# Turning the row maxima of four query tiles with one transpose and copying them to the query stack in four pieces

## The chip, the cores and the metric

The kernel runs on one core of a Trainium2 chip. The metric is device time in microseconds (us), the median of several runs. Engines are named as the profile names them: PE is TensorE (PEld its weight loads), DVE VectorE, ACT ScalarE, POOL GpSimd, SP the queue that starts most transfers. PSUM, the memory that PE writes, is called `ps` here; its eight banks are numbered by constants such as `M_`.

## What is computed

A layer of cross-attention followed by a mixture of experts, for 4 batches of 512 tokens of width 128:

```python
x = x + _L0_xattn_ref(_layernorm(x), ctx_1024, ctx_1024, ..., mask_SxS2_ik0)   # 16 heads of 8, 154 keys
x = x + _L0_ffn_ref(_layernorm(x), ...)                                        # top 2 of 16 experts + a shared FFN
...
scores = jnp.einsum('bhqd,bhkd->bhqk', q, k) / jnp.sqrt(jnp.float32(D_K))
scores = jnp.where(mask == 0, jnp.float32(-jnp.inf), scores)
attn = jax.nn.softmax(scores, axis=-1)
out = jnp.einsum('bhqk,bhkd->bhqd', attn, v)
...
logits = xf @ Wg
_, topi = jax.lax.top_k(logits, K)
gates = jax.nn.softmax(jnp.where(mask, logits, -jnp.inf), axis=-1)
```

The softmax subtracts a maximum of its row, so each query needs one number per head. The experts need, for each token, its rank among the tokens that picked the same expert.

## The kernel before

**Units.** The attention runs in 16 units: 4 batches (`b`) times 4 groups of heads (`g`, four heads each). A unit `m` has four query tiles of 128 rows (`q`, QT = 4). Its work on PE: keys and queries are projected (`keys`, `queries`; the helper `split_mm` at L1152 to L1154), scores with queries in the partitions are made in four steps of two tiles by two heads (`score_rows`, L1206 and L1208), and DVE takes their negated row maxima into `mpad` (`row_max`, L595). `turn_max` (L1220) turns `mpad` with four transposes into PSUM bank `M_`, one for each query tile, so that a maximum stands beside its query in the partitions 96 and up. ACT takes these 32 rows to the same partitions of the query stack `qs` (`q_max_rows`, L1008). The stack is an operand of the scores that the softmax uses (`scores`, L1234 and L1236, with the keys in the partitions, five tiles `t` a unit), so the maximum is subtracted inside the product. ACT takes exponents of each tile (`exponent`, L1015), and `weighted` (L1246, L1250) multiplies them with the values.

**Order.** Nothing is scheduled by a program: each engine's instructions stand in the order of its own `batch` function, and semaphores hold them together. Around the change, PE's `batch` has, for unit `g` of a batch: `scores(b, g, 4)`, `score_rows(b, g+1, 3)`, `queries(b, g+2)`, `turn_max(b, g+1)`, `weighted(b, g, 0)`, `turn_out` (L1264), `scores(b, g+1, 0)`, `scores(b, g+1, 1)`, `weighted(b, g, 1 to 4)`. ACT's has `exponent(b, g, 3)`, `q_hi(b, g+2)` (L1002, a part of the queries just made), `q_max_rows(b, g+1)`, `exponent(b, g, 4)`, and then the next unit's exponents. Two waits of `scores` matter here:

```python
reach(pe, exp_done, b, 20, n - 1)        # n = 5 * m + t: the exponents of tile n - 2 are taken, its bank is free
...
if t == 0:
    reach(pe, qmax_done, b, 4, m + 1)    # the maxima are in the query stack
```

So tile 0 of a unit waits for ACT's copy of the maxima, and tile 1 for the last exponents of the unit before, which on ACT stand behind that copy.

**Ranks.** `rank_rows(b)` (L1295 to L1303) counts picks before a token with small bf16 products into the same bank `M_`: four with ones that sum all tiles, one with a strict triangle, and three more with ones. It runs once a batch.

After the attention (about 161 us into the span) come the shared feed-forward and then the experts, in 47 blocks.

Of the kernel before, what the change touches and what calls it, by code (L numbers as in the profile page):

```python
# [17 lines left out]
ACT = mybir.ActivationFunctionType  # L18
# [7 lines left out]
P = 128  # L26
B, S, D = 4, 512, 128
NH, DK = 16, 8
SK = 154
SKP = 160  # L30
SKM = SK + 2
NG, HG = 4, 4
NE, H = 16, 256
NX = 18
NT = B * S // P
QT = S // P
# [69 lines left out]
def reach(eng, sem, i, per, k):  # L106

    if isinstance(i, int) and i * per + k <= 0:
        return
    eng.wait_ge(sem, i * per + k)  # L110
# [18 lines left out]
def build(nc, x, ctx_t, wq, wk, wv, wo, mask_q, mask_k, bias_cols, bv_rows, bo_rows, bs_rows, wg,  # L129
          w_shared, w_up, w_down, consts, out):  # L130
    stack = ExitStack()
    with stack:
        def sb(name, shape, dt=F32):
            return stack.enter_context(nc.sbuf_tensor(name, shape, dt))
# [36 lines left out]
        up_b, one_b = sb("up_b", [P, P], BF16), sb("one_b", [P, P], BF16)  # L171
# [7 lines left out]
        def sa(name, shape, dt=F32):  # L179
            return attention.enter_context(nc.sbuf_tensor(name, shape, dt))  # L180
# [6 lines left out]
        wk_hi, wk_lo = sa("wk_hi", [P, NG * P], F32R), sa("wk_lo", [P, NG * P], F32R)  # L187
        wv_hi, wv_lo = sa("wv_hi", [P, D], F32R), sa("wv_lo", [P, D], F32R)
        mbq, mbk = sa("mbq", [P, NG]), sa("mbk", [P, NG])
        mpad = sa("mpad", [P, 2, QT, P])  # L190
        vx, vl = sa("vx", [P, NH, 32]), sa("vl", [P, NG, HG, 32])

        c_hi, c_lo = sa("c_hi", [P, CW], F32R), sa("c_lo", [P, CW], F32R)
# [4 lines left out]
        q_part, qs = sa("q_part", [P, 2, S], F32R), sa("qs", [P, NG, S], F32R)  # L198
# [26 lines left out]
        ps = stack.enter_context(nc.psum_tensor("ps", [P, 8, 512], F32))  # L225

        Q_, M_, KS_, ST_, O_, T_ = 0, 1, 2, 4, 6, 7
# [31 lines left out]
        ident = cst[:, C_ID:C_ID + P]  # L259
# [97 lines left out]
        def _(dve):  # L357
# [157 lines left out]
                dve.tensor_tensor(x_lo[:, c * S:(c + 1) * S], ps[:, T_, :],  # L515
                                  x_hi[:, c * S:(c + 1) * S].bitcast(F32), ALU.subtract).then_inc(xlo_done, 1)

            low = 96 + HG
            dve.memset(mpad[:, :, :, 0:low], 0.0)
            for i in range(2):  # L520
                dve.memset(mpad[:, i, :, low + SK - P:low + SK - P + 1], MASKED)
            dve.memset(mpad[:, :, :, low + SK - P + 1:P], 0.0)
            for v, first in ((cum, 0), (nb, 1), (thr, P)):
                dve.memset(v[:, 0, :], float(first))
            dve.memset(mq_b[:, :, SK:SKM], MASKED / 2)
# [64 lines left out]
            def row_max(b, m, step):  # L590

                a = step % 2
                for i in range(2):
                    reach(dve, smax_mm, b, 32, 8 * m + 2 * step + i + 1)
                    dve.tensor_reduce(mpad[:, m % 2, step // 2 * 2 + i, 96 + 2 * a:98 + 2 * a],  # L595
                                      ps[:, KS_ + i, 0:2 * SKM].rearrange("p (c k) -> p c k", c=2),
                                      AX.X, ALU.max, negate=True).then_inc(max_done, 1)

# [30 lines left out]
            def batch(b):  # L629
                last = b == B - 1  # L630
                for g in range(NG):
# [5 lines left out]
                    if next1:  # L637
                        row_max(b, g + 1, 1)
# [4 lines left out]
                    if next1:  # L643
                        row_max(b, g + 1, 2)
                    if g == 0 and b >= 2:
                        slots(b - 2, 0)
                    if next1:
                        row_max(b, g + 1, 3)
# [78 lines left out]
            last = B - 1  # L727
# [227 lines left out]
        def _(act):  # L955
# [49 lines left out]
            def q_max_rows(b, m):  # L1005

                reach(act, mt_mm, b, 4, m + 1)
                act.activation(qs[96:128, m % 4, :], ps[96:128, M_, :], ACT.Copy).then_inc(qmax_done, 1)  # L1008

            def exponent(b, g, t):  # L1010

# [22 lines left out]
            def batch(b):  # L1034
                last = b == B - 1
                for g in range(NG):
# [25 lines left out]
                    if next1:  # L1062
                        q_max_rows(b, g + 1)
# [16 lines left out]
            def mask_rows():  # L1080

                act.wait_ge(consts_done, 1)
                low = 96 + HG
                for i in range(2):
                    act.activation(mpad[:, i, :, low:low + SK - P], mq_b[:, :, P:SK], ACT.Copy).then_inc(mpad_done, 1)

# [62 lines left out]
        def _(pe):  # L1149
# [61 lines left out]
            def turn_max(b, m):  # L1211
                reach(pe, max_done, b, 32, 8 * m + 8)
                reach(pe, qmax_done, b, 4, m)
                reach(pe, v_done, b, 1, m // 4 + 1)
                if m % 4 == 0:
                    reach(pe, lg_done, b, 1, m // 4 - 1)
                if m % 4 == 1:
                    reach(pe, rank_read, b, 1, m // 4 - 1)
                for q in range(QT):
                    last = pe.transpose(ps[:, M_, P * q:P * q + P], mpad[:, m % 2, q, :], ident)  # L1220
                last.then_inc(mt_mm, 1)

            def scores(b, m, t):

# [64 lines left out]
            def rank_rows(b):  # L1289

                pe.wait_ge(routing_set, 6)
                pe.wait_ge(sel_done, b + 1)
                picks = sel[:, QT * b:QT * b + QT, :]
                for t in range(QT):
                    pe.matmul(ps[:, M_, QT * NE:QT * NE + NE], one_b[:, :], picks[:, t, :], start=t == 0,  # L1295
                              stop=t == QT - 1, skip_group_check=True)
                pe.matmul(ps[:, M_, 0:QT * NE], up_b[:, :], picks.rearrange("p t e -> p (t e)"), start=True, stop=True,
                          skip_group_check=True)
                for t in range(QT - 1):
                    n = QT - 1 - t  # L1300
                    last = pe.matmul(ps[:, M_, NE * (t + 1):QT * NE].rearrange("p (a e) -> p a e", e=NE), one_b[:, :],
                                     picks[:, t:t + 1, :].to_broadcast([P, n, NE]), start=False, stop=True,
                                     skip_group_check=True)  # L1303
                last.then_inc(rank_mm, 1)

            def turn_batch(b, nb):
# [317 lines left out]
```

## Time and profile before

| | |
|---|---|
| device time, median of 3 runs | 286.8 us (286.78 to 287.54) |
| profiled execution, span from first to last instruction | 285.2 us |
| PE busy | 260.6 us, 91% |
| DVE busy | 205.1 us, 72% |
| ACT busy | 149.6 us, 52% |
| mean granted TensorE clock | 0.984 of full speed |

No device time is listed for the profiled execution by itself; its span is 1.6 us under the median of the runs. Matmuls overlap and their ends are modelled, so a busy PE can still be waiting between two starts; where a wait matters, the start times in the timeline and the idle times in brackets are the ones to read. A line of the timeline reads: start (us), length (us), engine, line of the kernel, operation, output <- inputs, shapes, count, and in brackets how long the engine was idle before it and what ended that.

### The profile page before, as it was taken

To read this page: it belongs to the slowest core of one execution; us is meant where nothing else is said; L and a number is where in the kernel's file an instruction comes from. 1 tells how busy PE (TensorE), PEld (TensorE's weight loads), DVE (VectorE), ACT (ScalarE), POOL (GpSimd) and SP (SyncE) were. 2 spreads that over 40 slices of the span, in tenths; PEclk is the share of its full clock that TensorE was granted. 3 is DMA by queue.
4 is the path that set the end of the run, shared out by engine and by line. 5 is a ranking of instruction groups with operands and counts; after the bars stand their busy time and mean duration, and the time that the engine had idled before them with its cause. 6 is when DMAs were issued, how large, how long until landed. Compare 5 with 4: busy or idle time off the path is not lost.

```text
span 285.2 us, 5905 instructions
## 1 busy us (share of the span) xinstructions
PE 260.6 (91%) x1741; PEld 199.8 (70%) x1753; DVE 205.1 (72%) x724; ACT 149.6 (52%) x316; POOL 147.4 (52%) x244
## 2 busy tenths in 40 slices
PE   7889899999899998999998989999999999999930
PEld 7754556556565665665645568898999999999920
DVE  2888566676857878878786598954377877887782
ACT  2545787665666657665665644313155545555500
POOL 3485725665334433458740744673046666666660
PEclk9999999999999999999999999999999999999985
DMA  6999980939893000001100110117846959788366
GB/s 199 385 359 396 404 328 3 110 40 116 239 391 144 1 2 0 0 3 37 39 2 0 47 32 19 58 47 213 236 122 208 296 161 280 259 227 267 72 244 221
DMA packets 28494, 44.25 MB, mean 155 GB/s; under 512 B 2752, under 2 KB 16064, under 8 KB 28464
## 3 DMA queue, kind: packets, MB, share of 16 engines
q1 hardware_dynamic: 21808, 36.57, 38.5%
q0 software_dynamic: 6656, 7.31, 11.9%
q8 instruction: 15, 0.25, 0.3%
q14 instruction: 15, 0.12, 0.1%
HBM read 27.05 MB, written 14.73 MB: 146 GB/s over the span
## 4 chain that ended last, share of the span: by engine, by line
PE 79%; DVE 10%; DMA 4%; issue 3%; ACT 2%; POOL 2%; POOLq 0%; DVEq 0%; SPq 0%; ACTq 0%
PE ps L1490 7%; PE ps L1496 7%; PE ps L1507 7%; PE ps L1208 7%; PE ps L1236 7%; PE ps L1250 6%; PE ps L1419 5%; PE ps L1246 4%; DVE mpad L595 4%; PE ps L1152 4%; PE ps L1206 4%; PE ps L1154 4%; PE ps L1153 4%; PE ps L1220 3%; PE ps L1264 2%
## 5 line engine op out<-in xcount | busy, mean ns | idle before, releaser
L595 DVE TENSOR_REDUCE mpad<-ps 128x2 f32<-128x312 f32 x128 | 55.7, 476 | 23.7 <-PE ps L1208 23.2
L950 POOL DMA_INDIRECT result_rows<-yo,dest x47 | 45.1, 959 | 36.1 <-DVE yo L797 35.5
L823 POOL TENSOR_SCALAR ks<-k_stack,cst 128x160 fp32r<-128x160 f32 x64 | 30.0, 483 | 52.7 <-DVE k_stack L567 52.6
L1015 ACT ACTIVATE pf<-ps 128x512 f32<-128x512 f32 x80 | 46.3, 598 | 14.0 <-PE ps L1250 10.7
L877 POOL DMA_INDIRECT slot_rows<-xr,slot x32 | 31.3, 979 | 22.8 <-issue 22.1
L1208 PE MATMUL ps<-ks,qs 96*128 96x312 f32 x128 | 40.9, 381 | 0.7 <-DVE mpad L595 0.4
L1236 PE MATMUL ps<-qs,ks 128*128 128x512 f32 x64 | 32.9, 517 | 0.5 <-ACT pf L1015 0.5
L1139 ACT ACTIVATE e_s<-ps,wu 128x128 f32<-128x128 f32 x62 | 19.4, 364 | 21.8 <-PE ps L1490 21.8
L1507 PE MATMUL ps<-wd,e_h 128*128 (+1 forms) x188 | 28.6, 276 | 0.6 <-DVE yo L797 0.6
L1208 PEld LDWEIGHTS ps<-ks,qs 96*128 96x128 f32 x128 | 24.1, 193 | 5.5 <-issue 2.9
L1507 PEld LDWEIGHTS ps<-wd,e_h 128*128 128x128 f32 x188 | 24.7, 192 | 0.8 <-issue 0.8
L785 DVE SCALAR_TENSOR_TENSOR e_h<-ps,wu,e_s 128x128 f32<-128x128 f32 x62 | 19.0, 346 | 8.4 <-PE ps L1496 7.7
L1206 PE MATMUL ps<-mq_b,identb 128*128 128x312 bf16 x64 | 19.1, 305 | 4.4 <-DVE mpad L595 3.8
L1206 PEld LDWEIGHTS ps<-mq_b,identb 128*128 128x128 bf16 x64 | 6.1, 96 | 23.1 <-issue 20.1
L1002 ACT ACTIVATE q_part<-ps,mbq,cst 128x512 fp32r<-128x512 f32 x15 | 11.7, 778 | 20.0 <-PE ps L1154 20.0
L1106 ACT ACTIVATE f_s<-ps,vec 128x512 f32<-128x512 f32 x16 | 11.0, 688 | 18.0 <-PE ps L1154 18.0
L1490 PE MATMUL ps<-x_t,wu 128*128 128x128 f32 x124 | 18.9, 275 | 0.0
L1496 PE MATMUL ps<-x_t,wu 128*128 128x128 f32 x124 | 18.9, 275 | 0.0
L1250 PE MATMUL ps<-pf,vx 128*32 128x512 f32 x128 | 17.0, 605 | 0.0
L1246 PE MATMUL ps<-pf,vl 128*128 128x512 f32 x32 | 16.4, 593 | 0.0
L1496 PEld LDWEIGHTS ps<-x_t,wu 128*128 128x128 f32 x124 | 16.3, 192 | 0.0
L1490 PEld LDWEIGHTS ps<-x_t,wu 128*128 128x128 f32 x124 | 16.3, 192 | 0.0
(195 smaller groups left out, 593.3 us busy)
## 6 DMA issues: line engine op xcount, KB each, us to landing
wu<-w_biased SPq DMA_DIRECT2D x31, 322.0 KB, 4.7
wr<-w_up SPq DMA_DIRECT2D x1, 5152.0 KB, 25.3
w_biased<-wr SPq DMA_DIRECT2D x1, 5152.0 KB, 16.7
slot_rows<-zero SPq DMA_DIRECT2D x1, 3120.0 KB, 27.3
xg<-slot_rows SPq DMA_DIRECT2D x12, 260.0 KB
wd<-w_down SPq DMA_DIRECT2D x1, 2048.0 KB, 12.3
xo<-result_rows SPq DMA_DIRECT2D x3, 512.0 KB, 5.0
xs<-bor POOLq DMA_DIRECT2D x1, 1024.0 KB, 11.3
```

What stands on the lines that cost most here:

```text
L595: dve.tensor_reduce(mpad[:, m % 2, step // 2 * 2 + i, 96 + 2 * a:98 + 2 * a], ps[:, KS_ + i, 0:2 * SKM].rearrange("p (c k) -> p c k", c=2) ...
L823: pool.tensor_scalar(ks[:, HG * (m % 4) + j, :], k_stack[:, m % 2, :], cst[:, C_SELM + j:C_SELM + j + 1], cst[:, C_SELO + j:C_SELO + j + 1 ...
L877: pool.indirect_dma_start(out=slot_dram[:, :], out_offset=bass.IndirectOffsetOnAxis(ap=slot[:, k, t:t + 1], axis=0), in_=xr[k][:, t, :], i ...
L950: pool.indirect_dma_start(out=result_dram[:, :], out_offset=bass.IndirectOffsetOnAxis(ap=dest[:, n:n + 1], axis=0), in_=yo[:, n % RO, :], ...
L1015: act.activation(pf[:, n % RP, :], ps[:, ST_ + n % 2, :], ACT.Exp, scale=DK ** -0.5).then_inc(exp_done, 1)
L1206: pe.matmul(o, identb[:, :], mq_b[:, q:q + 1, :].to_broadcast([P, 2, SKM]), start=True, stop=False, skip_group_check=True)
L1208: pe.matmul(o, qs[0:96, m % 4, P * q:P * q + P], ks[0:96, h:h + 2, 0:SKM], start=False, stop=True, skip_group_check=True).then_inc(smax_mm, 1)
L1236: pe.matmul(o, lhs, qs[:, g, :], start=t == 0, stop=True, skip_group_check=True).then_inc(st_mm, 1)
L1250: last = pe.matmul(ps[32 * j:32 * j + 32, O_, :], vx[:, HG * g + j, :], pf[:, n % RP, :], start=False, stop=True, skip_group_check=True)
L1490: last = pe.matmul(ps[:, A_ + n % 2, P * c:P * c + P], weights[:, P * c:P * c + P], rows, start=True, stop=True)
L1496: last = pe.matmul(ps[:, B_ + n % 2, P * c:P * c + P], weights[:, H + P * c:H + P * c + P], rows, start=True, stop=True)
L1507: last = pe.matmul(o, e_h[:, n % RH, P * c:P * c + P], wd[:, bass.ds(e, 1), D * c:D * c + D].rearrange("p a n -> p (a n)"), start=c == 0, ...
```

## The change

`mpad` is made 32 columns wide for a query tile in place of 128, so that one transpose of its 4 x 32 columns turns the maxima of all four tiles. They then stand in four groups of 32 partitions of `M_`, one for each tile, and ACT takes each group to the partitions 96 to 127 of the query stack with a copy of its own (32 partitions by 128 columns), where one copy (32 by 512) did all. In `rank_rows` the eight products become five: the four with ones are made wider and take over what the three later ones did, and the triangle comes last.

```diff
--- before.py
+++ after.py
@@ -187,7 +187,7 @@
         wk_hi, wk_lo = sa("wk_hi", [P, NG * P], F32R), sa("wk_lo", [P, NG * P], F32R)
         wv_hi, wv_lo = sa("wv_hi", [P, D], F32R), sa("wv_lo", [P, D], F32R)
         mbq, mbk = sa("mbq", [P, NG]), sa("mbk", [P, NG])
-        mpad = sa("mpad", [P, 2, QT, P])
+        mpad = sa("mpad", [P, 2, QT, 32])
         vx, vl = sa("vx", [P, NH, 32]), sa("vl", [P, NG, HG, 32])
 
         c_hi, c_lo = sa("c_hi", [P, CW], F32R), sa("c_lo", [P, CW], F32R)
@@ -515,11 +515,11 @@
                 dve.tensor_tensor(x_lo[:, c * S:(c + 1) * S], ps[:, T_, :],
                                   x_hi[:, c * S:(c + 1) * S].bitcast(F32), ALU.subtract).then_inc(xlo_done, 1)
 
-            low = 96 + HG
+            low = HG
             dve.memset(mpad[:, :, :, 0:low], 0.0)
             for i in range(2):
                 dve.memset(mpad[:, i, :, low + SK - P:low + SK - P + 1], MASKED)
-            dve.memset(mpad[:, :, :, low + SK - P + 1:P], 0.0)
+            dve.memset(mpad[:, :, :, low + SK - P + 1:32], 0.0)
             for v, first in ((cum, 0), (nb, 1), (thr, P)):
                 dve.memset(v[:, 0, :], float(first))
             dve.memset(mq_b[:, :, SK:SKM], MASKED / 2)
@@ -592,7 +592,7 @@
                 a = step % 2
                 for i in range(2):
                     reach(dve, smax_mm, b, 32, 8 * m + 2 * step + i + 1)
-                    dve.tensor_reduce(mpad[:, m % 2, step // 2 * 2 + i, 96 + 2 * a:98 + 2 * a],
+                    dve.tensor_reduce(mpad[:, m % 2, step // 2 * 2 + i, 2 * a:2 * a + 2],
                                       ps[:, KS_ + i, 0:2 * SKM].rearrange("p (c k) -> p c k", c=2),
                                       AX.X, ALU.max, negate=True).then_inc(max_done, 1)
 
@@ -1005,7 +1005,9 @@
             def q_max_rows(b, m):
 
                 reach(act, mt_mm, b, 4, m + 1)
-                act.activation(qs[96:128, m % 4, :], ps[96:128, M_, :], ACT.Copy).then_inc(qmax_done, 1)
+                for q in range(QT):
+                    last = act.activation(qs[96:128, m % 4, P * q:P * q + P], ps[32 * q:32 * q + 32, M_, 0:P], ACT.Copy)
+                last.then_inc(qmax_done, 1)
 
             def exponent(b, g, t):
 
@@ -1080,7 +1082,7 @@
             def mask_rows():
 
                 act.wait_ge(consts_done, 1)
-                low = 96 + HG
+                low = HG
                 for i in range(2):
                     act.activation(mpad[:, i, :, low:low + SK - P], mq_b[:, :, P:SK], ACT.Copy).then_inc(mpad_done, 1)
 
@@ -1216,9 +1218,7 @@
                     reach(pe, lg_done, b, 1, m // 4 - 1)
                 if m % 4 == 1:
                     reach(pe, rank_read, b, 1, m // 4 - 1)
-                for q in range(QT):
-                    last = pe.transpose(ps[:, M_, P * q:P * q + P], mpad[:, m % 2, q, :], ident)
-                last.then_inc(mt_mm, 1)
+                pe.transpose(ps[:, M_, 0:P], mpad[:, m % 2, :, :].rearrange("p q c -> p (q c)"), ident).then_inc(mt_mm, 1)
 
             def scores(b, m, t):
 
@@ -1292,15 +1292,11 @@
                 pe.wait_ge(sel_done, b + 1)
                 picks = sel[:, QT * b:QT * b + QT, :]
                 for t in range(QT):
-                    pe.matmul(ps[:, M_, QT * NE:QT * NE + NE], one_b[:, :], picks[:, t, :], start=t == 0,
-                              stop=t == QT - 1, skip_group_check=True)
-                pe.matmul(ps[:, M_, 0:QT * NE], up_b[:, :], picks.rearrange("p t e -> p (t e)"), start=True, stop=True,
-                          skip_group_check=True)
-                for t in range(QT - 1):
-                    n = QT - 1 - t
-                    last = pe.matmul(ps[:, M_, NE * (t + 1):QT * NE].rearrange("p (a e) -> p a e", e=NE), one_b[:, :],
-                                     picks[:, t:t + 1, :].to_broadcast([P, n, NE]), start=False, stop=True,
-                                     skip_group_check=True)
+                    pe.matmul(ps[:, M_, NE * (t + 1):QT * NE + NE].rearrange("p (a e) -> p a e", e=NE), one_b[:, :],
+                              picks[:, t:t + 1, :].to_broadcast([P, QT - t, NE]), start=t == 0, stop=False,
+                              skip_group_check=True)
+                last = pe.matmul(ps[:, M_, 0:QT * NE], up_b[:, :], picks.rearrange("p t e -> p (t e)"), start=False,
+                                 stop=True, skip_group_check=True)
                 last.then_inc(rank_mm, 1)
 
             def turn_batch(b, nb):
```

The order of ACT in the middle of a batch, before (L1002 is the part of the queries, L1008 the copy of the maxima, L1015 the exponents, L996 a part of the keys, L1027 the outputs):

```order
L1015 ACTIVATE pf<-ps 128x512 x2
L1002 ACTIVATE q_part<-ps,mbq,cst 128x512
L1008 ACTIVATE qs<-ps 32x512
L1015 ACTIVATE pf<-ps 128x512 x3
L996 ACTIVATE k_part<-ps,mbk,cst 128x160
L1027 ACTIVATE o_s<-ps 128x512
```

and with the change (lines below L1008 have moved by two):

```order
L1017 ACTIVATE pf<-ps 128x512 x2
L1002 ACTIVATE q_part<-ps,mbq,cst 128x512
L1009 ACTIVATE qs<-ps 32x128 x4
L1017 ACTIVATE pf<-ps 128x512 x3
L996 ACTIVATE k_part<-ps,mbk,cst 128x160
L1029 ACTIVATE o_s<-ps 128x512
```

Four copies stand where one stood, ahead of the same exponents; nothing else of ACT has another place.

PE around `turn_max` (L1220) of a middle unit, before:

```order
L1154 MATMUL ps<-x_hi,wq_lo 128x512
L1220 MATMUL ps<-cst,mpad 128x128 x4
L1246 MATMUL ps<-pf,vl 128x512
L1264 MATMUL ps<-cst,o_s 128x128 x4
L1236 MATMUL ps<-qs,ksl 128x512
L1234 MATMUL ps<-mk_b,identb 128x512
L1236 MATMUL ps<-qs,ks 128x512
```

and with the change, where the four transposes are one and the rest follows as it did:

```order
L1156 MATMUL ps<-x_hi,wq_lo 128x512
L1221 MATMUL ps<-cst,mpad 128x128
L1246 MATMUL ps<-pf,vl 128x512
L1264 MATMUL ps<-cst,o_s 128x128 x4
L1236 MATMUL ps<-qs,ksl 128x512
L1234 MATMUL ps<-mk_b,identb 128x512
L1236 MATMUL ps<-qs,ks 128x512
```

PE around `rank_rows`, before:

```order
L1208 MATMUL ps<-ks,qs 128x312 x2
L1295 MATMUL ps<-sel,one_b 128x16 x4
L1297 MATMUL ps<-sel,up_b 128x64
L1301 MATMUL ps<-sel,one_b 128x48
L1301 MATMUL ps<-sel,one_b 128x32
L1301 MATMUL ps<-sel,one_b 128x16
L1236 MATMUL ps<-qs,ks 128x512
```

and with the change, five products with the triangle behind the ones:

```order
L1210 MATMUL ps<-ks,qs 128x312 x2
L1295 MATMUL ps<-sel,one_b 128x64
L1295 MATMUL ps<-sel,one_b 128x48
L1295 MATMUL ps<-sel,one_b 128x32
L1295 MATMUL ps<-sel,one_b 128x16
L1298 MATMUL ps<-sel,up_b 128x64
L1236 MATMUL ps<-qs,ks 128x512
```

## Rows read from the trace of the kernel before

**Rows 1.** Stretches: busy us by engine with instruction counts, then clock, DMA share, GB/s.

```profile
107.00:143.40 36.40, 35.24 (x207) 22.08 (x210) 29.47 (x107) 22.59 (x41) 22.00 (x44) 1.00 0.05 16
143.40:161.00 17.60, 15.24 (x90) 8.52 (x96) 12.57 (x58) 11.13 (x20) 5.24 (x10) 1.00 0.02 8
```

**Rows 2.** The page, part 4: the chain that ended last, by engine and by line.

```profile
PE 79%; DVE 10%; DMA 4%; issue 3%; ACT 2%; POOL 2%; POOLq 0%; DVEq 0%; SPq 0%; ACTq 0%
PE ps L1490 7%; PE ps L1496 7%; PE ps L1507 7%; PE ps L1208 7%; PE ps L1236 7%; PE ps L1250 6%; PE ps L1419 5%; PE ps L1246 4%; DVE mpad L595 4%; PE ps L1152 4%; PE ps L1206 4%; PE ps L1154 4%; PE ps L1153 4%; PE ps L1220 3%; PE ps L1264 2%
```

**Rows 3.** Who waited for whom, whole span: total us, times, longest us.

```profile
DVE mpad L595 <- PE ps L1208: 23.2, 37, 1.6
...
PEld ps L1234 <- ACT pf L1015: 3.4, 14, 0.4
```

**Rows 4.** Timeline of ACT in one middle unit.

```profile
134.26 0.78 ACT L1002 ACTIVATE q_part<-ps,mbq,cst 128x512 fp32r<-128x512 f32 x1 [1.42 <-PE ps L1154]
135.06 0.59 ACT L1008 ACTIVATE qs<-ps 32x512 fp32r<-32x512 f32 x1
135.68 0.60 ACT L1015 ACTIVATE pf<-ps 128x512 f32<-128x512 f32 x1
```

**Rows 5.** Timeline of PE in the same unit.

```profile
133.82 0.40 PE L1154 MATMUL ps<-x_hi,wq_lo 128*128 128x512 f32 x1
134.22 0.66 PE L1220 MATMUL ps<-cst,mpad 128*128 128x128 f32 x4
134.72 1.02 PE L1246 MATMUL ps<-pf,vl 128*128 128x512 f32 x2
...
135.93 0.47 PE L1236 MATMUL ps<-qs,ksl 128*128 128x512 f32 x1
```

**Rows 6.** Timeline of PEld: first, same and last of the fourteen units that wait.

```profile
27.61 0.10 PEld L1234 LDWEIGHTS ps<-mk_b,identb 128*128 128x128 bf16 x1 [0.42 <-ACT pf L1015]
...
136.32 0.10 PEld L1234 LDWEIGHTS ps<-mk_b,identb 128*128 128x128 bf16 x1 [0.23 <-ACT pf L1015]
...
145.52 0.10 PEld L1234 LDWEIGHTS ps<-mk_b,identb 128*128 128x128 bf16 x1 [0.16 <-ACT pf L1015]
```

**Rows 7.** Groups by line and shape: count, busy us, mean ns, idle before.

```profile
L1002 ACT ACTIVATE q_part<-ps,mbq,cst 128x512 fp32r<-128x512 f32 x15 | 11.7, 778 | 20.0 <-PE ps L1154 20.0
...
L1220 PE MATMUL ps<-cst,mpad 128*128 128x128 f32 x64 | 10.5, 286 | 2.0 <-issue 0.8 <-DVE mpad L595 0.7
...
L1139 ACT ACTIVATE e_s<-ps,wr 128x128 f32<-128x128 f32 x32 | 10.0, 365 | 11.4 <-PE ps L1490 11.4
...
L1008 ACT ACTIVATE qs<-ps 32x512 fp32r<-32x512 f32 x16 | 9.4, 591 | 2.7 <-PE ps L1220 2.4
...
L996 ACT ACTIVATE k_part<-ps,mbk,cst 128x160 fp32r<-128x160 f32 x16 | 7.8, 485 | 13.9 <-PE ps L1154 13.9
```

**Rows 8.** Timeline of ACT: two neighbouring copies of 128 partitions, early in the kernel.

```profile
11.41 0.30 ACT L1093 ACTIVATE wv_hi<-wv_raw 128x128 fp32r<-128x128 f32 x1
11.61 0.20 ACT L1093 ACTIVATE wg_hl<-wg_s 128x16 fp32r<-128x16 f32 x1
```

**Rows 9.** Timeline of ACT: the copy of the maxima in the first and the last unit.

```profile
19.18 0.59 ACT L1008 ACTIVATE qs<-ps 32x512 fp32r<-32x512 f32 x1 [1.00 <-PE ps L1220]
...
153.21 0.59 ACT L1008 ACTIVATE qs<-ps 32x512 fp32r<-32x512 f32 x1 [1.40 <-PE ps L1220]
153.82 0.60 ACT L1015 ACTIVATE pf<-ps 128x512 f32<-128x512 f32 x1
```

**Rows 10.** Timeline of PE around the rank products of one batch.

```profile
131.02 0.26 PE L1295 MATMUL ps<-sel,one_b 128*128 128x16 bf16 x4
...
131.24 0.48 PE L1236 MATMUL ps<-qs,ks 128*128 128x512 f32 x1
```

**Rows 11.** Timeline of DVE at the start.

```profile
0.97 0.72 DVE L519 MEMSET mpad<- 128x800 f32 x1 [0.97 <-PEq L1617]
...
5.39 0.87 DVE L364 BATCH_NORM_STATS2 bn<-xs 128x6 f32<-128x128 f32 x4 [3.57 <-DMA xs<-x]
```

## The prediction

> **What bounds the kernel now.** I read the stretches first [rows 1]: in the middle of the attention PE is busy 35.24 of 36.40 us, at a granted clock of 1.00 (the upper level, 2.4 GHz), ACT only 22.59. The chain that ended last says the same [rows 2]: 79% of the span is PE's, 3% of it (some 8.6 us) the transposes of L1220, while ACT has 2%. A reader could stop here: three of four transposes go, so three quarters of 8.6 us, 6.4 us, come off. But the ends of matmuls are modelled, and a chain that follows a busy PE doesn't show a wait between two starts. So the waits come next [rows 3]: the weight load of L1234 waited for exponents of ACT (L1015) 14 times, 3.4 us in all. That is tile 1 of a unit, which needs the last exponents of the unit before. Its place is in the timelines of one middle unit. On ACT [rows 4], L1002 starts at 134.26, 0.04 us behind the end of L1154 on PE (133.82 + 0.40) [rows 5]; the copy L1008 follows at 135.06, the exponents at 135.68, and they end at 136.28. On PE's load row [rows 6] L1234 starts at 136.32, 0.04 us later, after an idle time of 0.23. The first of the fourteen units idles 0.42 us there and the last 0.16. So in these units the path runs from the queries' last product (L1154) through three ACT instructions in a row, L1002, L1008 and L1015, to L1234. It doesn't pass through the transposes: they run beside L1002 (134.22 to 134.88, L1002 ending at 135.04), and PE then has L1246 and L1264 to do before it needs the maxima at 135.93. The two units left are the first and the last, where L1008 waits for the transposes themselves, 1.00 and 1.40 us [rows 9].
>
> **The change part by part.**
>
> *Transposes.* 48 of 64 go. Four take 0.50 us from the first start to the next product's (134.22 to 134.72) [rows 5], so three fewer free 0.38 us of PE a unit. In the fourteen units this is worth nothing: PE comes 0.38 us earlier to L1236 and L1234 and waits that much longer for ACT, which had already let it wait. Were that cover gone, it would be worth 16 x 0.38 = 6.0 us. In the first and the last unit the copies start when the transposes end. Four show 0.66 us, one some 0.29 [rows 5, 7], so they start about 0.35 us sooner.
>
> *Copies.* One copy of 32 x 512 (0.59 us) becomes four of 32 x 128. The trace has none of that shape. The slope comes from two forms of one kind: L996 with 160 columns takes 485 ns and L1002 with 512 takes 778 [rows 7], which is 293 / 352 = 0.83 ns for a column. A copy of 128 columns is 384 columns shorter than L1008's 591 ns: 591 - 320 = 271 ns. What decides is whether neighbours overlap. Copies of 128 partitions do: one of 0.30 us starts at 11.41, the next at 11.61, 0.10 before its end [rows 8]. The copy of the maxima doesn't: L1002 ends at 135.04 and it starts at 135.06, it ends at 135.65 and the exponents start at 135.68 [rows 4]; at 153.80 and 153.82 it is the same [rows 9]. It is the one instruction of ACT here that works on 32 partitions from 96 up. The new copies also write there and read from 0, 32, 64 and 96. They are nearer to L1008 than to rows 8, so I take no overlap, with the gap of about 0.025 us: 4 x 0.27 + 3 x 0.025 - 0.59 = **0.56 us more for a unit**.
>
> The Trainium skill (ScalarE: Activation LUTs, section What ACT_TABLE_LOAD costs) says that an ACTIVATE with immediate scale and bias takes 186 ns plus 0.833 ns for a column and that neighbours overlap by about 93 ns. By that page the four would add an estimated 4 x 0.20 - 0.52 = 0.28 us to a unit, 3.9 us in fourteen. The trace agrees with its slope and its length (613 ns estimated, 591 measured), but shows no overlap around L1008.
>
> *Bounds of a copy.* Below: with the overlap of 0.10 us between the four alone, 4 x 0.27 - 3 x 0.10 - 0.59 = 0.19 us more; with it at their two outer neighbours as well (0.10 and the gap of 0.025 each), 0.06 us less than before. Above: L1139, which takes 128 columns from PSUM with a bias per partition, has 365 ns [rows 7]; four of these are 4 x 0.365 + 3 x 0.025 - 0.59 = 0.95 us more, room for whatever reading from other partitions costs.
>
> *Who waits.* Behind the copies on ACT stand the exponents of tile 4, then the next unit's. Behind L1234 on PE stands all the rest of the unit. Nothing takes the delay back: DVE waits 23.2 us, 37 times, for L1208 [rows 3], so the row maxima follow PE's starts, and the next queries follow the maxima. So each of fourteen units becomes longer by what its copies add: 14 x 0.56 = **7.8 us**. In the first and the last unit the copies add 0.56 and start 0.35 sooner: 2 x 0.21 = **0.4 us**.
>
> *Ranks.* Eight products take 0.22 us from the first start to the next product (131.02 to 131.24) [rows 10], 0.028 each; three fewer in 4 batches are 0.34 us at most, and nothing where PE then waits anyway. I take **-0.1 us**. The wider products have 64 columns at most, no more than the triangle had.
>
> *Clearing `mpad`.* DVE's 0.72 us at the start shrinks, but DVE then waits 3.57 us for the input [rows 11]: nothing, and 0.7 us at most were that load earlier. No transfer is added or moved past another; SP and POOL issue what they did.
>
> *Sum.* 7.8 + 0.4 - 0.1 = 8.1 us. The profiled span would go from 285.2 to 293.3, and the median, 1.6 us above that span now, from 286.8 to **294.9 us**.
>
> **The rivals.** (0.3%, or 0.9 us, is about what a measurement of this kernel can tell from no change.)
>
> *The four copies overlap one another* though not their neighbours. For: all four have one shape and write the same partitions, and rows 8 show that neighbours of one shape overlap. Against: each reads from another group of partitions, and no row of that kind overlaps. It adds 0.19 us a unit: 14 x 0.19 - 2 x 0.16 - 0.1 = 2.2 us, **289.0 us**. The Trainium skill's rule on overlap (the page and section named above) would have it so between the four, and this trace denies it only around L1008.
>
> *Copies from other partitions are dearer*, 0.365 us each: 14 x 0.95 + 2 x 0.60 - 0.1 = 14.4 us, **301.2 us**. Nothing in the trace speaks for it but that no copy there crosses partitions.
>
> *Nothing measurable*: the four overlap one another and one of their two neighbours, 0.19 - 0.13 = 0.06 us a unit: 14 x 0.06 - 2 x 0.29 - 0.1 = 0.2 us, **287.0 us**.
>
> *Faster*: all overlap, as rows 8 would have it everywhere. Place: ACT between L1002 and the exponents. Price: -0.06 us a unit, 14 x -0.06 - 2 x 0.41 - 0.1 = -1.8 us, **285.0 us**. It decides from a step of 0.15 us from copy to copy, since four steps then equal the 0.62 us from L1008 to L1015 now. Only below that does any of the 6.0 us of PE come through. Against it stand the gaps around L1008.
>
> **How the numbers follow.** No overlap 0.60, the four overlap 0.22, dearer 0.05, nothing measurable 0.06, faster 0.07. The forecast is the first, 294.9 us; its own range, with copies of 0.25 to 0.29 us and the gap (0.49 to 0.65 us a unit), is 293.8 to 296.3. The range that leaves out no more than 0.18 takes in the second case with half a microsecond below it for its size: 288.5 to 296.5. The first three cases are slower by over 0.3%: 0.87; same 0.06; faster 0.07.
>
> **What would show it.** In the profile of the changed kernel the starts of the four copies should stand some 0.30 us apart, and the exponents behind them start 1.18 us after the first copy, not 0.62. The idle time of PEld before L1234, 0.16 to 0.42 now, should be about 0.56 + 0.38 = 0.9 us longer, still ended by ACT. A unit should be 0.56 us longer from one turn of the maxima to the next, and the stages after the attention as long as before. If the step is about 0.17 us, the second case holds; under 0.15, the faster one. The chain of reasons is wrong, not only a size, if the copies are long and the unit isn't longer (then something took the delay back), or if L1234 is released by PE's own work.

## The result and the profile after

The changed kernel takes 294.2 us (median of 4 runs, 293.84 to 294.72) against 286.8 us before, a ratio of 1.0257 with a 95% interval of 1.024 to 1.0273: 7.4 us slower. The profiled execution took 294.11 us, its span is 292.3 us (285.2 before, so 7.1 more), and its mean granted clock 0.986. The forecast was 294.9.

The page of the changed kernel: busy times (part 1) and the chain that ended last, by engine (part 4).

```profile
PE 261.4 (89%) x1693; PEld 196.1 (67%) x1693; DVE 204.8 (70%) x724; ACT 157.1 (54%) x364; POOL 147.6 (50%) x244
...
PE 68%; ACT 11%; DVE 9%; issue 6%; DMA 3%; POOL 2%; POOLq 0%; DVEq 0%; ACTq 0%; SPq 0%
```

ACT was 2% of the chain [rows 2] and is 11%, PE fell from 79% to 68%: in the attention the chain now goes through ACT's row of instructions. The timeline of ACT in the unit of [rows 4], 6.2 us later in the span:

```profile
140.43 0.78 ACT L1002 ACTIVATE q_part<-ps,mbq,cst 128x512 fp32r<-128x512 f32 x1 [1.41 <-PE ps L1156]
141.24 1.10 ACT L1009 ACTIVATE qs<-ps 32x128 fp32r<-32x128 f32 x4
142.37 1.18 ACT L1017 ACTIVATE pf<-ps 128x512 f32<-128x512 f32 x2
```

From the first copy to the exponents it is 142.37 - 141.24 = 1.13 us, where it was 0.62 [rows 4]: 0.51 us more. The chain of the unit before shows the four copies apart (start, length, what):

```profile
131.40 0.29 ACT q_part L1002
131.69 0.51 issue
132.20 0.27 ACT qs L1009
132.47 0.01 issue
132.48 0.17 ACT qs L1009
132.65 0.11 issue
132.76 0.27 ACT qs L1009
133.03 0.01 issue
133.04 0.27 ACT qs L1009
133.31 0.03 issue
133.33 0.61 ACT pf L1017
133.94 0.05 issue
133.99 0.39 PE ps L1234
```

They start at 132.20, 132.48, 132.76 and 133.04, 0.28 us apart, and one lasts 0.268 us (median of 64, none under 0.265; where the chain prints a shorter piece with "issue" behind it, as at 132.48, the copy's own row is the whole length), so each begins only when the one before it has ended. PE and its weight loads in the unit of [rows 5, 6]:

```profile
140.41 0.33 PE L1221 MATMUL ps<-cst,mpad 128*128 128x128 f32 x1
140.77 1.10 PE L1246 MATMUL ps<-pf,vl 128*128 128x512 f32 x2
...
142.44 0.47 PE L1236 MATMUL ps<-qs,ksl 128*128 128x512 f32 x1
143.02 0.39 PE L1234 MATMUL ps<-mk_b,identb 128*128 128x512 bf16 x1
```

```profile
140.74 0.30 PEld L1246 LDWEIGHTS ps<-pf,vl 128*128 128x128 f32 x2 [0.19 <-issue]
...
142.41 0.19 PEld L1236 LDWEIGHTS ps<-qs,ksl 128*128 128x128 f32 x1 [0.34 <-issue]
143.01 0.10 PEld L1234 LDWEIGHTS ps<-mk_b,identb 128*128 128x128 bf16 x1 [0.42 <-ACT pf L1017]
```

From the turn to tile 1's load it is 143.01 - 140.41 = 2.60 us, before 136.32 - 134.22 = 2.10: the 0.51 us of the copies, less 0.01. The turn of the maxima comes 9.12 us after that of the unit before (140.41 after 131.29); before it was 8.58 (134.22 after 125.64). The last turn is at 159.60, before at 152.51, which is the whole 7.1 us of the span: 0.18 us more from the first turn to the second, then 0.43 to 0.53 us in each stretch. From the last turn to the end it is 132.7 us in both, so the stages behind the attention stayed as they were.

Three waits of the changed kernel, whole span (total us, times, longest us):

```profile
DVE mpad L595 <- PE ps L1210: 32.9, 42, 2.4
...
PEld ps L1236 <- issue: 7.9, 14, 1.7
...
PEld ps L1234 <- ACT pf L1017: 6.3, 15, 0.4
```

DVE waits 9.7 us longer for PE's scores than in [rows 3]. It follows PE's starts and takes nothing of the delay back.

### The profile page after: what moved, and what is told of

Same layout as the page of the kernel before. It is cut to its first block, busy times and chain, and to the rows that moved or that the text cites. A ratio compares the mean times of both kernels' runs of the same rounds, so it can differ in the third digit from the quotient of the medians.

```text
span 292.3 us, 5845 instructions
## 1 busy us (share of the span) xinstructions
PE 261.4 (89%) x1693; PEld 196.1 (67%) x1693; DVE 204.8 (70%) x724; ACT 157.1 (54%) x364; POOL 147.6 (50%) x244
## 4 chain that ended last, share of the span: by engine, by line
PE 68%; ACT 11%; DVE 9%; issue 6%; DMA 3%; POOL 2%; POOLq 0%; DVEq 0%; ACTq 0%; SPq 0%
PE ps L1486 7%; PE ps L1492 7%; PE ps L1503 7%; PE ps L1210 7%; PE ps L1250 5%; ACT qs L1009 5%; PE ps L1415 5%; PE ps L1236 4%; PE ps L1156 4%; PE ps L1154 4%; PE ps L1155 4%; PE ps L1208 4%; ACT pf L1017 3%; PE ps L1234 3%; DVE mpad L595 3%
## 5 line engine op out<-in xcount | busy, mean ns | idle before, releaser
L1017 ACT ACTIVATE pf<-ps 128x512 f32<-128x512 f32 x80 | 46.2, 598 | 14.0 <-PE ps L1250 12.3
L1236 PE MATMUL ps<-qs,ks 128*128 128x512 f32 x64 | 32.9, 516 | 0.5 <-ACT pf L1017 0.5
L1002 ACT ACTIVATE q_part<-ps,mbq,cst 128x512 fp32r<-128x512 f32 x15 | 11.7, 778 | 19.9 <-PE ps L1156 19.9
L1009 ACT ACTIVATE qs<-ps 32x128 fp32r<-32x128 f32 x64 | 17.1, 268 | 2.7 <-PE ps L1221 1.7
L1246 PE MATMUL ps<-pf,vl 128*128 128x512 f32 x32 | 17.4, 625 | 0.0
L1492 PEld LDWEIGHTS ps<-x_t,wu 128*128 128x128 f32 x124 | 16.3, 192 | 0.0
```

Source lines behind the costliest of these rows:

```text
L1009: last = act.activation(qs[96:128, m % 4, P * q:P * q + P], ps[32 * q:32 * q + 32, M_, 0:P], ACT.Copy)
L1017: act.activation(pf[:, n % RP, :], ps[:, ST_ + n % 2, :], ACT.Exp, scale=DK ** -0.5).then_inc(exp_done, 1)
L1236: pe.matmul(o, lhs, qs[:, g, :], start=t == 0, stop=True, skip_group_check=True).then_inc(st_mm, 1)
L1492: last = pe.matmul(ps[:, B_ + n % 2, P * c:P * c + P], weights[:, H + P * c:H + P * c + P], rows, start=True, stop=True)
```

## The experiments

Each ratio stands to the kernel before, run on the same chip. The first group asks what made the copies long: their number, reading from other partitions, or something in their order.

**Four copies without the crossing.** The kernel before, with its four transposes; only the copy is split, and each piece reads and writes the partitions 96 to 127.

```diff
-                act.activation(qs[96:128, m % 4, :], ps[96:128, M_, :], ACT.Copy).then_inc(qmax_done, 1)
+                for q in range(QT):
+                    last = act.activation(qs[96:128, m % 4, P * q:P * q + P], ps[96:128, M_, P * q:P * q + P], ACT.Copy)
+                last.then_inc(qmax_done, 1)
```

> The kernel before with its four transposes, and the copy alone split in four, each from the partitions 96 to 127 that the one copy read. If it is the number of copies on ACT's path that costs (no overlap, 0.28 us from one start to the next, 1.13 us in place of 0.62), every one of 16 units is 0.51 us longer: 8.2 us, 295.0 us. If it is the reading from other partitions that keeps the copies from overlapping, these four overlap by 0.10 us each, a unit is 0.2 us longer, and the time is 290.0 us.

Measured: 289.41 us, ratio 1.0081 [1.0057, 1.0105]. ACT in a middle unit:

```profile
136.26 0.78 ACT L1002 ACTIVATE q_part<-ps,mbq,cst 128x512 fp32r<-128x512 f32 x1 [1.41 <-PE ps L1156]
137.06 0.76 ACT L1009 ACTIVATE qs<-ps 32x128 fp32r<-32x128 f32 x4
137.85 1.22 ACT L1017 ACTIVATE pf<-ps 128x512 f32<-128x512 f32 x2
```

The four take 0.76 us and one 0.260 (median), so they start (0.76 - 0.26) / 3 = 0.167 us apart and overlap by 0.09. To their neighbours of 128 partitions the gap is as before (0.02 and 0.03). First copy to exponents is 0.79 us, 0.17 more than before, and 16 x 0.17 = 2.7 us is near the measured 2.5. So copies on 32 partitions from 96 up do overlap one another, and their number alone is a third of the loss. The overlap is the one that the Trainium skill states (ScalarE: Activation LUTs, section What ACT_TABLE_LOAD costs: neighbours overlap by about 93 ns); here 0.260 - 0.167 = 0.093 us.

**The same crossing four times.** The changed kernel, but all four copies read the partitions 0 to 31. It leaves out the maxima of tiles 1 to 3, which get those of tile 0.

```diff
-                    last = act.activation(qs[96:128, m % 4, P * q:P * q + P], ps[32 * q:32 * q + 32, M_, 0:P], ACT.Copy)
+                    last = act.activation(qs[96:128, m % 4, P * q:P * q + P], ps[0:32, M_, 0:P], ACT.Copy)
```

> The changed kernel with its four copies all reading partitions 0 to 31, so that the maxima of tile 0 serve all four tiles and those of the other three are left out of the computation. The copies still write to other partitions than they read. If a change of the partitions read from one copy to the next keeps them apart, these have 0.167 us from start to start as the four in place had, 0.79 us from the first copy to the exponents, and the time is 286.9 + 14 x 0.17 - 2 x 0.18 - 0.1 = 288.8 us. If the crossing itself keeps them apart, the step stays 0.278 us and the time 294.2 us.

Measured: 289.18 us, ratio 1.0083 [1.0059, 1.0107].

```profile
135.74 0.78 ACT L1002 ACTIVATE q_part<-ps,mbq,cst 128x512 fp32r<-128x512 f32 x1 [1.42 <-PE ps L1156]
136.54 0.74 ACT L1009 ACTIVATE qs<-ps 32x128 fp32r<-32x128 f32 x4
137.31 1.18 ACT L1017 ACTIVATE pf<-ps 128x512 f32<-128x512 f32 x2
```

Every one of these copies crosses from 0 to 96 and they overlap all the same: (0.74 - 0.253) / 3 = 0.16 us apart, each 0.253 us long. With the count of instructions, their shapes and everything else as in the changed kernel, 5.0 us of the 7.4 are gone. The overlap is lost when one copy reads other partitions than the one before it, not by crossing: in the changed kernel the fourth copy, from 96 to 96, doesn't cross and doesn't overlap either. Nor is it that one piece of data is read four times, since the four flat copies read four different pieces. At the two outer ends, 136.52 to 136.54 and 137.28 to 137.31, it is lost here too, though L1002, the copies and L1017 all read from partition 0 up: there the partitions written change (from 0, from 96, from 0), and their number.

For VectorE the Trainium skill has a rule of this kind (VectorE: DVE Perf Modes, section Two Vector instructions with no wait between them): an instruction starts only when the earlier ones have finished if its input or its output starts in another group of 32 partitions than the last one in that memory. Every overlap and every gap of ACT around these copies is as that rule would have it, in the two kernels above, in the changed one and in [rows 4, 8]. That ACT follows it beyond these pairs isn't shown.

**One turn, one copy.** The changed kernel with one copy of 32 x 512 that reads tile 0's maxima four times (those of tiles 1 to 3 are left out).

```diff
-                for q in range(QT):
-                    last = act.activation(qs[96:128, m % 4, P * q:P * q + P], ps[32 * q:32 * q + 32, M_, 0:P], ACT.Copy)
-                last.then_inc(qmax_done, 1)
+                act.activation(qs[96:128, m % 4, :].rearrange("p (q c) -> p q c", q=QT),
+                               ps[0:32, M_, 0:P].unsqueeze(1).to_broadcast([32, QT, P]), ACT.Copy).then_inc(qmax_done, 1)
```

> The changed kernel with one transpose and one copy of 512 columns: it reads the maxima of query tile 0 four times, from partitions 0 to 31, so the maxima of the other three tiles are left out of the computation. If the transposes lie beside ACT's work in fourteen units, as predicted, only the first and the last unit gain 0.35 us each and the ranks 0.1: 286.0 us. If PE's transposes are on the path and the copies only hid that, 16 x 0.38 us come off: 280.7 us. A copy from other partitions that is dearer than one of the same 512 columns in place would show as over 0.59 us.

Measured: 286.17 us, ratio 0.9966 [0.9949, 0.9984]. So 48 transposes fewer, the ranks and the smaller `mpad` together give some 1.0 us, and most of that isn't in the fourteen units. Weight loads of a middle unit (turn, tile 0, tile 1):

```profile
133.69 0.14 PEld L1220 LDWEIGHTS ps<-cst,mpad 128*128 128x128 f32 x1 [0.45 <-DVE mpad L595]
...
135.16 0.19 PEld L1235 LDWEIGHTS ps<-qs,ksl 128*128 128x128 f32 x1
135.77 0.10 PEld L1233 LDWEIGHTS ps<-mk_b,identb 128*128 128x128 bf16 x1 [0.42 <-ACT pf L1016]
```

```profile
134.51 0.58 ACT L1008 ACTIVATE qs<-ps 32x512 fp32r<-32x512 f32 x1
```

Tile 0 starts 0.2 us sooner behind the turn (1.47 us; before 135.91 - 134.22 = 1.69), and tile 1 waits for the exponents 0.42 us instead of 0.23: 2.08 us behind the turn, 2.10 before. ACT sets that time, and the transposes lay beside it. From the first turn to the second it is 6.62 us, before 6.95: there the 0.33 us come through. In the last unit tile 1 comes 0.2 us sooner (1.81 us behind the turn, before 2.02). The crossing copy lasts 0.58 us, L1008 0.59 [rows 4], so crossing costs nothing.

By the ratios the change comes apart like this: one turn with one copy takes 1.0 us off, four copies with one source put 3.4 us on, and the overlap that is lost when each reads another group puts 5.0 us more on, 7.4 in all.

**The ranks alone.** The kernel before with the five products of `rank_rows`.

```diff
...
-                    pe.matmul(ps[:, M_, QT * NE:QT * NE + NE], one_b[:, :], picks[:, t, :], start=t == 0,
...
+                    pe.matmul(ps[:, M_, NE * (t + 1):QT * NE + NE].rearrange("p (a e) -> p a e", e=NE), one_b[:, :],
...
```

> The kernel before with the five rank products alone. Three products of some 0.025 us fewer in each of 4 batches, partly beside waits: 286.5 us, between 286.4 and 286.8. A rival by which the ranks carry part of the change's time gives over 287.5 us.

Measured: 286.77 us, ratio 0.9983 [0.9972, 0.9994]: 0.2 to 0.8 us by the interval. The profiles show less: both spans are 285.2 us, and from the first turn to the last it is 134.0 us in both. More than the 0.1 us of the forecast isn't shown.

The second group asks how much ACT's place in the path is worth, and whether the change pays once ACT is out of the way. The edit is the place of two calls in ACT's order.

**Exponents ahead, in the kernel before.** `exponent(b, g, 4)` goes ahead of the query part and the copy.

```diff
                     exponent(b, g, 3)
...
+                    exponent(b, g, 4)
                     if next2:
                         q_hi(b, g + 2)
                     if next1:
                         q_max_rows(b, g + 1)
-                    exponent(b, g, 4)
```

> The kernel before with ACT's exponents of tile 4 moved ahead of the queries' part (L1002) and the copy of the maxima, into the time when ACT waits for the queries. If the path runs L1002, copy, exponents, L1234, the exponents leave it and the 3.4 us that L1234 waits in fourteen units come off, less what PE then meets: 283.7 us, between 283.2 and 284.8. If that wait only shows beside PE's own work (modelled ends of matmuls), nothing changes: 286.8 us.

Measured: 285.89 us, ratio 0.9961 [0.9946, 0.9977], faster, but by 1.1 us where 3.1 were expected.

```profile
133.29 0.42 PEld L1220 LDWEIGHTS ps<-cst,mpad 128*128 128x128 f32 x4 [0.45 <-DVE mpad L595]
...
134.97 0.19 PEld L1236 LDWEIGHTS ps<-qs,ksl 128*128 128x128 f32 x1
135.31 0.10 PEld L1234 LDWEIGHTS ps<-mk_b,identb 128*128 128x128 bf16 x1
```

No exponent is waited for any more, yet L1234 still comes 0.34 us after tile 0's load and 2.02 us after the turn (2.10 before). The load before it ended at 135.16, so 0.15 us of the gap is PE's own pace, not a wait. The 0.23 us in [rows 6] held 0.08 us of slack. Over the units L1234 comes up to 0.27 us sooner behind the turn, 1.2 us in all, and that is about what came. In four of the fourteen units, the third of each batch, it comes no sooner: there the kernel before already has it at PE's own 2.03 us, as in the last of [rows 6] (145.52 - 143.49).

**Exponents ahead, in the changed kernel.** The same move.

> The changed kernel with the exponents of tile 4 ahead of the queries' part and the four copies. L1234 then waits for the copies by way of tile 0 alone: some 2.34 us from the turn of the maxima to L1234, where it was 2.60 (and 2.10 before the change). 14 x 0.26 us come off: 290.5 us. If the four copies had cost only because the exponents stood behind them, the time would come back to that of the kernel before, 286.9 us or less.

Measured: 290.24 us, ratio 1.0113 [1.0096, 1.013]: 3.9 us under the changed kernel, 3.4 above the one before.

```profile
139.43 0.19 PEld L1236 LDWEIGHTS ps<-qs,ksl 128*128 128x128 f32 x1 [0.50 <-issue]
139.76 0.10 PEld L1234 LDWEIGHTS ps<-mk_b,identb 128*128 128x128 bf16 x1 [0.15 <-issue]
```

The turn starts at 137.42, so tile 1 follows it by 2.34 us instead of 2.60. Now tile 0 is what waits, for the copies themselves (138.25 + 1.10 = 139.35 in ACT's row). The new copies hold PE even without an exponent behind them.

**Copies ahead of the query part too**, in the kernel before and in the changed one:

```diff
                     exponent(b, g, 3)
...
+                    exponent(b, g, 4)
+                    if next1:
+                        q_max_rows(b, g + 1)
                     if next2:
                         q_hi(b, g + 2)
-                    if next1:
-                        q_max_rows(b, g + 1)
-                    exponent(b, g, 4)
```

> The kernel before the change with both moves. Its one copy was not late with the exponents moved alone (tile 0 1.71 us behind the turn, as in the kernel before), so PE's own products bound the unit and this is the time of that run, 285.9 us, between 285.5 and 286.3. If the copy was what tile 0 waited for, the time falls by up to 0.2 us a unit, to 283 us.

> As the run before, with the copies ahead of the queries' part as well: they start 0.36 us behind the turn and end 1.13 us later, tile 0 follows at some 1.53 us and L1234 at 1.84, 0.26 us sooner than in the kernel before the change: 286.9 - 14 x 0.26 + 0.2 = 283.5 us. If PE or the later query stack (DVE's part of it comes 1.1 us later) bounds the unit, the time is 286 us or more.

Measured: 291.78 us (1.0178 [1.0146, 1.0211]) and 292.28 us (1.0162 [1.0125, 1.0199]). The first missed by 6 us; of the second's two cases the slow one holds, PE or the later query stack. One wait of the first, whole span, and then DVE and PE in one unit of the last batch (its turn starts at 138.31):

```profile
DVE qs L574 <- ACT q_part L1002: 15.3, 12, 2.3
```

```profile
140.49 0.75 DVE L574 SCALAR_TENSOR_TENSOR qs<-ps,vec,q_part 128x512 fp32r<-128x512 f32 x1 [1.36 <-ACT q_part L1002]
...
143.45 0.87 DVE L595 TENSOR_REDUCE mpad<-ps 128x2 f32<-128x312 f32 x2
```

```profile
144.08 0.71 PE L1208 MATMUL ps<-ks,qs 96*128 96x312 f32 x2 [0.70 <-DVE mpad L595]
```

ACT's part of the queries now comes after the copy. DVE's L574 needs it and DVE works in order: it waited 3.1 us for that part before, now 15.3. The row maxima stand behind it with ten small instructions between. They start 5.14 us after the turn here, 4.31 in the same unit of the kernel before, and PE's next scores wait 0.70 us for them: the unit is 10.11 us long, not 9.27. In the third and fourth batch four units lose 0.5 to 0.9 us each and one 0.35; those of the second batch are no longer than before. Part of the loss is clock: the changed order leaves PE idle for 2.03 us ahead of a step of scores (the line below), and the windows then show (us, busy time of PE, PEld, DVE, ACT, POOL, granted clock, DMA share, GB/s):

```profile
32.98 0.29 PE L1206 MATMUL ps<-mq_b,identb 128*128 128x312 bf16 x1 [2.03 <-DVE mpad L595]
```

```profile
31.00:35.00 4.00, 1.57 (x10) 1.15 (x11) 2.06 (x6) 2.71 (x8) 2.62 (x5) 1.00 1.03 404
35.00:39.00 4.00, 4.00 (x13) 2.67 (x12) 1.47 (x3) 2.74 (x6) 2.34 (x7) 0.57 1.03 409
39.00:43.00 4.00, 4.00 (x28) 2.42 (x28) 2.23 (x6) 3.02 (x8) 0.00 (x0) 1.00 0.62 245
```

From 35 to 39 us the clock is 0.57 on the mean and 0.50 from 36 to 38, the lower of its two levels, 1.2 GHz. A product of the queries (L1152) lasts 0.63 us there, where it lasts 0.40 at 1.00. The kernel before keeps 1.00 in these windows; its idle time at that step is 0.66 us.

**Half of the copies on DVE**, with the exponents ahead and with the exponents in their old place. Tiles 0 and 1 stay on ACT; DVE copies tiles 2 and 3 behind its last row maxima of the unit, and PE waits for both.

```diff
-                for q in range(QT):
+                for q in range(2):
                     last = act.activation(qs[96:128, m % 4, P * q:P * q + P], ps[32 * q:32 * q + 32, M_, 0:P], ACT.Copy)
...
+                for q in range(2, QT):
+                    last = dve.tensor_copy(qs[96:128, m % 4, P * q:P * q + P], ps[32 * q:32 * q + 32, M_, 0:P])
+                last.then_inc(qmax_dve, 1)
```

> The changed kernel with the exponents of tile 4 early, and the four copies shared: tiles 0 and 1 on ACT, tiles 2 and 3 on DVE, right behind its last row maxima. ACT then ends its two copies some 1.40 us behind the turn (0.02 + 0.80 + 0.58), so PE's own products bound tile 0, 1.51 us behind the turn as with one copy (1.71 in the kernel before), and L1234 follows at 1.82 in place of 2.10: 286.9 - 14 x 0.28 - 0.8 = 282.2 us. If DVE, which now waits for the turn and has two more copies, bounds the unit instead, the time is 285 us or more. If ACT's copies were not the cause of the loss, it stays near 290.2 us, the time with the exponents early and four copies on ACT.

> The same sharing of the copies, with the exponents of tile 4 where the kernels before and after have them. ACT's path is then 0.80 for the queries' part, 0.58 for two copies, and the exponents: 0.04 us shorter than before the change. 14 x -0.04, some -0.8 in the first and the last unit, and -0.1 for the ranks: 285.4 us. If DVE bounds the unit, 286.9 us or more.

Measured: 293.89 us (1.0246 [1.0223, 1.0269]) and 293.48 us (1.0217 [1.0192, 1.0241]). Both forecasts missed, by 12 and 8 us; the case named beside them, that DVE bounds the unit, holds. In some units of the first the sharing does what was hoped: 8.32 and 8.31 us where the kernel before has 8.58. In nine of the sixteen, tile 0 comes 2.14 to 2.19 us behind the turn, before 1.68: DVE stands at the copy waiting for the turn, and what is queued behind it comes late:

```profile
56.03 0.60 DVE L603 CAST qs<-ps 32x128 fp32r<-32x128 f32 x2 [0.42 <-PE ps L1232]
56.66 0.69 DVE L515 TENSOR_TENSOR x_lo<-ps,x_hi 128x512 fp32r<-128x512 f32 x1
```

```profile
57.50 0.63 PE L1276 MATMUL ps<-cst,o_s 128*128 128x128 f32 x4 [0.53 <-DVE x_lo L515]
```

This unit is of the second batch, with the clock at 1.00; to the next turn it is 8.89 us, before 8.52, so here the loss is of the wait alone. Between 31 and 39 us the clock of this kernel too falls, to 0.84 and 0.74.

**One copy and the exponents ahead.** The kernel with one turn and one copy from above (maxima of tiles 1 to 3 left out), with the exponents ahead: ACT is off the path and the transposes can show.

> The changed kernel with one copy of tile 0's maxima for all four tiles (those of the other three are left out of the computation) and the exponents of tile 4 early. With ACT's exponents off the path the transposes should be worth something: tile 0 comes 1.51 us behind the turn in place of 1.71, L1234 at 1.82 in place of 2.02 in the run that moved the exponents alone: 286.9 - 14 x 0.28 - 0.8 = 282.2 us. If the transposes are worth nothing even then, 285.2 us.

Measured: 283.59 us, ratio 0.9869 [0.9848, 0.989], 1.4 us over what was expected. Its runs spread from 282.77 to 285.21, and the profiled one is the longest: its clock is 0.76 and 0.82 in the windows 31 to 35 and 35 to 39 us, where the kernel before has 1.00.

```profile
132.07 0.14 PEld L1220 LDWEIGHTS ps<-cst,mpad 128*128 128x128 f32 x1 [0.44 <-DVE mpad L595]
...
133.90 0.10 PEld L1233 LDWEIGHTS ps<-mk_b,identb 128*128 128x128 bf16 x1 [0.15 <-issue]
```

Tile 1 follows the turn by 1.83 us, with four transposes and the same order by 2.02: the three transposes are worth 0.19 us a unit once nothing covers them, an estimated 3 us in all, half of the 6.0 that the prediction gave for that case. From the fourth turn to the last, where both profiles have a clock of 1.00, the two kernels take 105.9 and 108.1 us: 2.2 us in twelve units, 0.18 each.

**Exponents ahead and the ranks**, in the kernel before: the version that computes everything and takes what was of use.

> The kernel before with the exponents early and the five rank products, each faster alone: 285.9 - 0.1 = 285.8 us, between 285.4 and 286.1. A rival by which both shorten the same wait gives 285.9 us too, so this is the version to keep rather than a test.

Measured: 285.86 us, ratio 0.9964 [0.9951, 0.9977], no better than the exponents alone (0.9961). Both are faster than the kernel before and the changed one.

## Why the prediction came out as it did

**The path: right for ten of the fourteen units.** From the queries' last product through L1002, the copies and the exponents to L1234, and not through the transposes. With one turn and one copy the unit kept its 2.08 us (2.10 before); with four copies it took 2.60. In the third unit of each batch the kernel before had no such wait: the 0.15 or 0.16 us printed there stay when the exponents are out of the way. The longer copies made one, so the forecast hardly suffered: 2.03 us became 2.50.

**The copies' length and step: right, the size a little large.** 0.268 us against 0.27, no overlap, and a gap of 0.01 us where 0.025 was taken: 0.51 us a unit, not 0.56. 14 x 0.51 = 7.1 us against 7.8. That there is no overlap was right by luck in part, as the next step shows.

**The reason for the step: wrong.** It was that copies on 32 partitions from 96 up, as L1008 is, don't overlap. Four such copies with one source overlap by 0.09 us, with or without crossing (steps 0.167 and 0.16). By that reason the four flat copies would have taken 295.0 us, and they take 289.41. What the new copies do that no row of before showed is to change the partitions they read from one to the next; the prediction has this only as an argument against a rival. L1008 changes the partitions it reads and writes against both its neighbours, from 0 up to 96 up and back, which fits its gaps [rows 4]; so they pointed the right way. That neighbours of one shape overlap isn't in [rows 8] either: its two copies have 128 and 16 columns. What they share is 128 partitions from 0 up. The rival of four overlapping copies forecast 289.0 us, and that is what the kernel takes (289.18) when the source stays the same.

**First and last unit: near.** 0.4 us was forecast. The load of tile 0 comes 0.19 us later behind the turn in the first unit, that of tile 1 0.12 in the last: 0.3 us. The terms give 7.1 + 0.3 us less what the ranks save, between the 7.1 by which the profiled span grew and the 7.4 of the medians.

**The idle time before L1234: missed.** It was to grow by 0.9 us in that one place. It is 0.42 us there against 0.23. In the queue of weight loads tile 0's L1236 stands ahead, and it waits for the copies themselves: 0.34 us in the unit shown, with 0.19 us more before L1246, and 0.39 to 0.58 in the other middle units, where only some 0.04 lies before L1246. Before, there was no such wait in these units. Together it is some 0.7 us more in a unit, the 0.51 of the copies and the 0.2 by which PE now comes sooner (0.38 in the prediction). The delay was right and its place wrong: the longer copies hold two waits of `scores`, and only the second was counted.

**Transposes worth nothing there: nearly right; 6.0 us without cover: too much.** In the third unit of each batch one turn brought L1234 0.05 us nearer (1.98 us behind the turn, before 2.03). With the exponents ahead it was 0.19 us a unit, not 0.38. A quarter of the 0.50 us was taken for one transpose; to the next product one takes 0.21, so three fewer free at most 0.29.

**Ranks, 0.1 us:** 0.2 to 0.8 by the interval alone, nothing in the profile and nothing beside the early exponents; open at this size. **Clearing `mpad` and the later stages:** unchanged, as forecast.

After the result I took the idle time of PEld before L1234 for slack that a move of ACT's instructions would give back. One move gave 1.1 us of the 3.4 in [rows 3], and the orders that moved or shared the copies as well stood 5 to 7 us above the kernel before. That DVE could take L574 or L515 later at no cost was my error there.

## What to carry to other kernels

Count the instructions on the engine that lies in the path, not on the one that is busiest: this change took 48 transposes off a PE that was busy 91% of the span, and paid with 48 copies on an ACT that was busy 52%, because in that stretch ACT's order was the path. Before fewer, larger operations are given up for a layout that needs several small ones, look whether neighbours of exactly that kind overlap, with their sources changing as they will; here four copies that overlap would have cost 3.4 us, and the lost overlap cost 5.0 more. And when a queue is reordered to take a wait out, follow what waits on the other engine's queue behind the instruction that has become later.

## What the runs showed of the hardware

- Neighbouring ACT copies of 32 x 128 into the same partitions overlap by 0.09 us when they read the same partitions (step 0.167 us from 96 to 96, 0.16 us from 0 to 96), and not at all when each reads another group of 32 (step 0.28). A copy that crosses partitions lasts no longer for it: 0.58 us against 0.59 for 32 x 512. Where a copy reads from the same partition up as its neighbour but writes from another (the outer ends in the kernel with one source), the overlap is missing as well; there the number of partitions changes with it, and the two weren't told apart.
- The idle time printed before a weight load isn't all a wait. Before L1234, 0.15 us stand there even with nothing to wait for (the load that follows tile 0's in the kernel with one copy and early exponents).
- With the copy ahead of the query part, an idle time of PE of 2.03 us early in the attention was followed by a clock of 0.57 from 35 to 39 us. Four other kernels of these lost clock between 31 and 39 us, one of them (one copy, exponents ahead) with no idle time there over 0.95 us; the kernel before and the changed one kept 1.00. Whether the idle time brings the clock down, no run here tests.
